# Storing the skewed bias table straight from SBUF in the preparation of a transformer layer, in place of a DRAM-to-DRAM copy within attention

**Trace summary.** How to read it: one execution, slowest core, us unless ns; L and a number is a source line. 1 busy time by engine, 2 the same in 40 slices (tenths; PEclk the granted TensorE clock), 3 DMA queues, 4 the chain that set the end, 5 groups by cost and what they waited for, 6 DMA issues and landing times. The chain is left out here.

```text
span 3651.6 us, 49891 instructions
## 1 busy us (share of the span) xinstructions
PE 3398.9 (93%) x16274; PEld 2695.7 (74%) x16274; DVE 1941.5 (53%) x3088; ACT 1709.4 (47%) x2243; POOL 1937.0 (53%) x1158
## 2 busy tenths in 40 slices
PE   5999999999999999999999489999999999999997
PEld 3666767766766667677676378888888888888886
DVE  2665674765756756747667444433444334443443
ACT  2564674664656746746647433222333223332232
POOL 2675785775766857757758524343343433434331
PEclk9999999999999999999999799999999999999999
DMA  6652453443533524434534411111111111111110
GB/s 181 113 145 73 100 126 86 107 119 85 135 94 79 141 73 108 117 88 106 126 90 97 143 48 41 41 40 40 32 40 40 40 40 32 40 40 41 40 32 17
DMA packets 126946, 290.42 MB, mean 80 GB/s; under 512 B 33808, under 2 KB 58640, under 8 KB 125656
## 3 DMA queue, kind: packets, MB, share of 16 engines
q1 hardware_dynamic: 120988, 268.97, 30.3%
q10 hardware_dynamic: 5776, 19.17, 2.0%
HBM read 165.33 MB, written 36.08 MB: 55 GB/s over the span
## 5 line engine op out<-in xcount | busy, mean ns | idle before, releaser
L476 POOL TENSOR_TENSOR p_lo<-probs,p_hi 120x900 fp32r<-120x900 f32 (+1 forms) x512 | 1087.9, 2140 | 485.0 <-ACT p_hi L549 369.2
L632 DVE CUSTOM_DVE_ANT_0 st<-st,bias 120x900 f32<-120x900 f32 x512 | 562.5, 1105 | 344.0 <-PE st L734 340.2
L647 DVE TENSOR_TENSOR probs<-st,bias 120x900 f32<-120x900 f32 (+1 forms) x512 | 558.3, 1091 | 218.1 <-PE st L757 129.9
L1099 ACT ACTIVATE g<-h_ps,b_col 128x360 f32<-128x360 f32 x320 | 179.5, 561 | 1023.2 <-PE h_ps L1280 1023.2
L546 ACT ACTIVATE probs<-probs 120x900 f32<-120x900 f32 (+1 forms) x512 | 486.1, 949 | 248.9 <-DVE probs L647 246.5
L1177 DVE TENSOR_TENSOR h_lo<-g,h_hi 128x360 fp32r<-128x360 f32 x320 | 192.2, 600 | 747.8 <-ACT h_hi L1104 747.8
L549 ACT ACTIVATE p_hi<-probs 120x900 fp32r<-120x900 f32 (+1 forms) x512 | 490.5, 958 | 49.2 <-ACT probs L546 3.0
L1280 PE MATMUL h_ps<-parts_hi,w_hi 128*128 128x360 f32 x1280 | 418.2, 327 | 4.9 <-issue 4.9
L1280 PE MATMUL h_ps<-parts_hi,w_lo 128*128 128x360 f32 x1280 | 419.3, 328 | 0.0
L1280 PE MATMUL h_ps<-parts_lo,w_hi 128*128 128x360 f32 x1280 | 416.8, 326 | 0.0
L943 POOL TENSOR_TENSOR res<-res,g_row 120x512 f32<-120x512 f32 x117 | 159.7, 1392 | 464.2 <-PE z_ps L1269 446.3
(11 more groups left out here) (99 smaller groups left out, 5352.9 us busy)
## 6 DMA issues: line engine op xcount, KB each, us to landing
bias<-skew SPq DMA_DIRECT2D x256, 210.9 KB, 4.8
w_qk<-qk_weights SPq DMA_DIRECT2D x64, 512.0 KB, 6.0
q_hi<-q_hi SPq DMA_DIRECT2D x128, 225.0 KB, 3.9
x_lo<-x_t SPq DMA_DIRECT2D x32, 450.0 KB, 6.7
k_hilo<-k_padded SPq DMA_DIRECT2D x64, 225.0 KB, 2.8
k_hi<-k_padded SPq DMA_DIRECT2D x64, 225.0 KB, 4.6
k_hilo<-qk_lo SPq DMA_DIRECT2D x64, 225.0 KB, 4.7
q_lom<-qk_lo SPq DMA_DIRECT2D x64, 225.0 KB, 4.9
```

The costliest lines, as they stand in the source:

```text
L476: nc.gpsimd.tensor_tensor(p_lo[0:m, s % LO_RING], probs[0:m, s % FULL_RING], p_hi[0:m, s % HI_RING].bitcast(F32), ALU.subtract).then_inc(l ...
L632: nc.vector.tensor_tensor_reduce(a, a, window(h, TILE, top), 1.0, -3e38, ALU.add, ALU.max, maxima[:, t:t + 1]).then_inc(maxed, 1)
L647: nc.vector.tensor_tensor(halves(probs[0:m, s % FULL_RING, :]), ring[HELD["S", s]][0:m, :, 0:HALF], window(h, m, top), ALU.add).then_inc(b ...
```

**Old kernel.**

| | before |
|---|---|
| median of 3 runs | 3648.24 us |
| lowest to highest | 3642.19 to 3653.36 us |
| the profiled execution, its time | 3653.36 us |
| the profiled execution, its span | 3651.6 us |
| granted TensorE clock, mean | 0.981 |
| busy PE / DVE / ACT / POOL | 3398.9 / 1941.5 / 1709.4 / 1937.0 us |

**Computes.**

```python
B, GH, GW, D = (8, 30, 30, 512)
NH, FF = (8, 2048); DK = D // NH
q = heads(x_seq @ w_q + b_q)
k = heads(x_seq @ w_k + b_k)
v = heads(x_seq @ w_v + b_v)
dist_idx, dir_idx = _spatial_indices(H, W)   # 900 x 900, from the displacement alone
bias = (dist_bias[dist_idx] + dir_bias[dir_idx]).transpose(2, 0, 1)
scores = jnp.einsum('bhid,bhjd->bhij', q, k) / jnp.sqrt(jnp.float32(DK))
attn = jax.nn.softmax(scores + bias[None], axis=-1)
ctx = jnp.einsum('bhij,bhjd->bhid', attn, v)
attn_out = _layer_norm(ctx @ w_o + b_o + x_seq, ln1_g, ln1_b)
h = jax.nn.gelu(attn_out @ w1 + b1, approximate=False)
out = _layer_norm(h @ w2 + b2 + attn_out, ln2_g, ln2_b)
```

**Change tried.** The table is no longer stored as `u`. At the end of its part of `prepare`, SyncE issues 30 stores, one for each column w, each of which reads 63 rows of 30 values from the 8 partitions of `u_sb` and writes them to `skew`, and waits for all 30. The eight DRAM-to-DRAM stores and the waits for them leave `attention`, where the loads of the bias of heads 0, 1 and 2 now follow the first weights directly. Beside this, `w_v` is loaded and split ahead of `x` in `prepare`.

```diff
--- before.py
+++ after.py
@@ -84,12 +84,13 @@
         first_x_landed = sem("first_x_landed")
         u_ready = sem("u_ready")
         u_copied = sem("u_copied")
-        u_stored = sem("u_stored")
+        skew_stored = sem("skew_stored")
         x_hi_done = sem("first_x_hi")
         w_hi_done = sem("w_hi_done")
         w_lo_done = sem("w_lo_done")
         split_stored = sem("split_stored")
         constant_step = sem("constant_step")
+        u_view = u_sb[:, :].rearrange("h (r c) -> h r c", c=UCOLS)
 
         with nc.Block() as block:
             @block.sync
@@ -104,15 +105,18 @@
                                      dram[name][k * P:(k + 1) * P, :].rearrange("p (c n) -> p c n", c=PAIRS))\
                           .then_inc(raw_landed[i], 16)
                 with sp.Fori(0, KC) as k:
+                    sp.dma_start(wv[:, 1, bass.ds(k, 1)].rearrange("p a n -> p (a n)").bitcast(F32),
+                                 dram["w_v"][bass.ds(k * P, P), :]).then_inc(raw_landed[2], 16)
+                with sp.Fori(0, KC) as k:
                     sp.dma_start(x_lo[:, bass.ds(k, 1)].rearrange("p a n -> p (a n)").bitcast(F32),
                                  dram["x_t"][bass.ds(k * P, P), 0:S]).then_inc(first_x_landed, 16)
-                with sp.Fori(0, KC) as k:
-                    sp.dma_start(wv[:, 1, bass.ds(k, 1)].rearrange("p a n -> p (a n)").bitcast(F32),
-                                 dram["w_v"][bass.ds(k * P, P), :]).then_inc(raw_landed[2], 16)
 
                 sp.wait_ge(u_copied, NCH)
-                sp.dma_start(dram["u"], u_sb[:, :]).then_inc(u_stored, 16)
-                sp.wait_ge(u_stored, 16)
+
+                for w in range(GRID):
+                    sp.dma_start(dram["skew"][:, w].rearrange("h (r c) -> h r c", c=GRID),
+                                 u_view[:, :, GRID - 1 - w:2 * GRID - 1 - w]).then_inc(skew_stored, 16)
+                sp.wait_ge(skew_stored, 16 * GRID)
 
             @block.scalar
             def _(act):
@@ -122,11 +126,11 @@
                     for c in range(PAIRS):
                         nc.scalar.activation(qk_split[:, c, i, 0], qk_split[:, c, i, 1].bitcast(F32),
                                              ACT.Copy).then_inc(w_hi_done, 1)
+                act.wait_ge(raw_landed[2], 16 * KC)
+                nc.scalar.activation(wv[:, 0], wv[:, 1].bitcast(F32), ACT.Copy).then_inc(w_hi_done, 1)
                 act.wait_ge(first_x_landed, 16 * KC)
                 for k in range(KC):
                     nc.scalar.activation(x_hi[:, k], x_lo[:, k].bitcast(F32), ACT.Copy).then_inc(x_hi_done, 1)
-                act.wait_ge(raw_landed[2], 16 * KC)
-                nc.scalar.activation(wv[:, 0], wv[:, 1].bitcast(F32), ACT.Copy).then_inc(w_hi_done, 1)
                 act.wait_ge(w_lo_done, 2 * PAIRS)
                 act.dma_start(dram["qk_weights"].rearrange("c p n -> p c n"),
                               qk_split[:, :, :, :, :, :].rearrange("p c i s k n -> p c (i s k n)").bitcast(F32)).then_inc(split_stored, 16)
@@ -145,12 +149,12 @@
                         dve.wait_ge(w_hi_done, n)
                         nc.vector.tensor_tensor(qk_split[:, c, i, 1], qk_split[:, c, i, 1].bitcast(F32),
                                                 qk_split[:, c, i, 0].bitcast(F32), ALU.subtract).then_inc(w_lo_done, 1)
+                dve.wait_ge(w_hi_done, n + 1)
+                nc.vector.tensor_tensor(wv[:, 1], wv[:, 1].bitcast(F32), wv[:, 0].bitcast(F32),
+                                        ALU.subtract).then_inc(w_lo_done, 1)
                 for k in range(KC):
                     dve.wait_ge(x_hi_done, k + 1)
                     nc.vector.tensor_tensor(x_lo[:, k], x_lo[:, k].bitcast(F32), x_hi[:, k].bitcast(F32), ALU.subtract)
-                dve.wait_ge(w_hi_done, n + 1)
-                nc.vector.tensor_tensor(wv[:, 1], wv[:, 1].bitcast(F32), wv[:, 0].bitcast(F32),
-                                        ALU.subtract).then_inc(w_lo_done, 1)
 
             @block.gpsimd
             def _(pool):
@@ -233,7 +237,6 @@
         x_split = sem("x_split")
         wqk_landed = [sem("wq_part_landed"), sem("wk_part_landed")]
         small_landed = sem("small_landed")
-        skew_stored = sem("skew_stored")
         bias_landed = [sem(f"bias_landed{n}") for n in range(BIAS_RING)]
         qk_ready = sem("qk_ready")
         qk_staged = sem("qk_staged")
@@ -343,11 +346,6 @@
             stop = top - S
             return halves(bias[0:rows, h % BIAS_RING, top:(stop if stop >= 0 else None):-1])
 
-        def store_skew(eng, h):
-
-            rows = bass.AP(dram["u"].tensor, h * (UROWS * UCOLS) + GRID - 1, [[UCOLS, UROWS], [-1, GRID], [1, GRID]])
-            eng.dma_start(dram["skew"][h].rearrange("w (r c) -> r w c", c=GRID), rows).then_inc(skew_stored, 16)
-
         def each_image(eng, image):
 
             with eng.Fori(0, images - 1) as b:
@@ -397,16 +395,12 @@
                 load_weights(0, 0)
                 load_weights(1, 0)
                 for h in range(BIAS_RING):
-                    store_skew(sp, h)
-                    sp.wait_ge(skew_stored, 16 * (h + 1))
                     load_bias(h)
                 for i in range(2):
                     sp.wait_ge(qk_ready, i + 1)
                     load_weights(i, 1)
                 pack_upper(0, 0)
                 pack_lower(0, 0)
-                for h in range(BIAS_RING, NH):
-                    store_skew(sp, h)
 
                 def image(b, has_next):
                     for h in range(NH):
@@ -417,9 +411,6 @@
                             pack_upper(b, h + 1)
                         if h % 2 == 0:
                             pack_lower(b, h + 1)
-                        if 0 < h < NH - 2:
-
-                            sp.wait_ge(skew_stored, 16 * NH)
                         if 0 < h < NH - 2 or has_next and h:
                             sp.wait_ge(biased, b * STEPS + TILES * h)
                             load_bias({NH - 2: 2, NH - 1: 0}.get(h, h + 2))
@@ -1321,7 +1312,6 @@
 
 
 def build(nc, dram, images=IMAGES):
-    dram["u"] = nc.dram_tensor("u", (NH, UROWS * UCOLS), F32, kind="Internal").ap()
     with ExitStack() as ctx:
         def sb(name, shape, dt=F32):
             return ctx.enter_context(nc.sbuf_tensor(name, shape, dt))
```

**After the run.** The edit cost 1.7% of the run time.

The kernel became slower: 3710.36 us, median of 4 runs (3707.09 to 3715.37), against 3650.8 us for the kernel before on the same chips; the ratio is 1.0168, 95% interval 1.0145 to 1.0191: a loss of under 2%, but clear of the noise. The profiled execution took 3716.0 us, its span 3714.3 us at the same mean clock of 0.981, against a span of 3651.6 us before: 62.7 us more.

What follows compares the result with a forecast made beforehand. TensorE was taken to bound the kernel (93% busy), with the change acting ahead of it at the preparation's end. Sum: 3648 + 50 - 4 = 3694 us, 8 in 10 within 3670 to 3738; slower 0.91.

Steps and rivals of the forecast that it cites:

- The boundary: End of the preparation: attention begins only there; predicted to move from about 47 us to 90 to 108, TensorE idle throughout.
- The number of rows: Skew stores: 15,120 rows of 120 bytes before and after, so no smaller; eight heads' worth predicted to take 50 to 70 us.
- the later start: Start of attention: preparation ends likeliest at 97 us in place of 47, adding 50 us to the time.
- The share with the weight store: In the preparation: skew stores share the DMA engines with the split-weight store, adding about 8 us.
- The eight-partition rival: Skew stores: reading only eight partitions keeps half the DMA engines busy; stores about 100 us, time near 3740; no separate chance.
- The 4 us that were to come back: In attention: TensorE, busy 8.7 of 10 us amid the old queued stores, regains about 4 us without them.
- Earlier bias rows: In attention: gain nothing, because DVE's first bias addition waits for the scores and not for a bias load.
- the missing trip of u through DRAM: In the preparation: removing the u round trip saves nothing, because it ended under the weight store.
- the exchange of x_t and w_v: In the preparation: moves only work finished before the boundary; no gain counted.

**Why the prediction was right, and what it mis-sized.**

**The main cause.** The change moves 15,120 small row copies from a place where they ran beside attention to a place where every engine waits for them. The preparation ends at about 106.5 us in place of 47, TensorE's first matmul of attention begins 60.2 us later, at 114.66 in place of 54.51, and the kernel takes 59.6 us more. In six variants that changed only how the stores are made, TensorE started 38 to 72 us later than in the kernel before and the time was 35 to 75 us longer, each pair within about 7 us. With the old DRAM-to-DRAM stores merely moved into the preparation the kernel was already 35 us slower.

**The boundary.** The prediction said that attention begins only when the preparation ends, and that TensorE would stand idle throughout the stores. That was right. From 45 us to the boundary no compute engine is busy.

**The number of rows.** The prediction counted 15,120 rows of 120 bytes both before and after, eight stores of 1890 against thirty of 504, and took that for equal work. The count is right and the trace shows all 15,120. It also took the price of the new rows from the old ones: 8.6 us for a head's store alone and 6.3 us queued, so 50 to 70 us for eight heads, and 8 us more for sharing the DMA engines with the split-weight store. Its likeliest end of the preparation, 97 us, gives the stores about 67 us from 30 us on. They took 74.5 us (30.7 to 105.2), and the preparation ended at 106.5 us, within the 90 to 108 allowed. This price is the mis-sized term: the 50 us for the later start measured 59.4. The share with the weight store measured about 10 us in place of 8: in the 21.5 us before that store's last packet only 2603 rows moved, and the other 12,517 took 53.0 us, which is 8.0 us for as many rows as a head has.

**What was luck in it.** The 6.3 us is not what the old rows cost. It divides the time for which five stores occupied the queue, 87.2 to 118.7 us, but the first of their rows moved only at 94.8 us; the 9,450 rows took 25.3 us, 5.1 us a head. In the preparation, after the weight store's last packet, the old stores took 4.7 us a head (13,359 rows in 33.1 us). So the price was too high for the old stores and too low for the new ones, and the first error covered part of the second. Priced by the old rows themselves, eight heads would have been an estimated 41 us (8 times 5.1) and the forecast nearly 20 us lower, further from what was measured. That 97 came so near 106.5 is partly luck.

**Where the extra came from.** The same thirty stores took 56.6 us when they read u from DRAM, and 55.4 us when its eight rows lay on partitions 0, 4, ... 28 of SBUF in place of 0 to 7. So some 19 us of the 74.5 are due to eight neighbouring partitions as the source. The other 10 us over the old stores' 46.7 (56.6 less 46.7, both from DRAM) go with the new shape, thirty stores of 504 rows in place of eight of 1890. The weight store runs beside a part of each, so a check without it: after its last packet the rows moved at 236 a us from the neighbours, 328 from the spread partitions, 318 from DRAM in the new shape and 403 in the old, which for 15,120 rows is again 18 us for the neighbours and 10 for the shape. The number of engines differs little, 8 against 9, read from the 4-byte packets that end each store's part on an engine; what about the shape costs the 10 us, the length of a store, the order of its rows or that one engine, stays open. The issuing queue is not the cause: with the stores shared between two queues, 3749 packets moved in 15 us, as with one. That agrees with the Trainium skill, DMA: Bandwidth & Descriptors, section Issuing engines are not separate DMA queues, which says that all issuers end on the same 16 engines.

**The eight-partition rival.** The prediction named the danger of a source on only eight partitions, and gave it 100 us of stores and a time near 3740, on the ground that half of the DMA engines would be busy. The sign was right and the reason was not. By those 4-byte packets the new stores do use 8 engines each, but the old ones used 9. And with each store cut into two of four partitions, 4 engines to a store, the rate fell only from 250 to 213 packets a us. What the runs show instead is that the rate depends on which partitions of SBUF hold the data. The Trainium skill, SBUF — State Buffer, section Door 1: The DMA port swizzle, says that partitions 0 to 3 share one DMA port and 4 to 7 another, while the set 0, 4, ... 28 reaches eight. The trace agrees in direction: 250 packets a us from the neighbours, 333 from the spread set. It does not show that the ports are the mechanism: stores that each read only partitions 0 to 3 or only 4 to 7 moved 213 packets a us, far more than half of 250, though two of them may have been under way at once. By the page's 27 GB/s a port two ports would carry an estimated 54 GB/s; the rows of 120 bytes reached 30 GB/s and rows of 360 bytes 41, so bytes alone are not the limit there, and what a port does with short rows stays open.

**The 4 us that were to come back.** The prediction took TensorE's 8.7 busy us of 10, amid the old stores, for their cost. With the stores gone and the DMA engines idle the same work shows 8.86 of 10, the next 20 us show 9.14 and 9.00 of 10 in both kernels, and from its first matmul to the feed-forward attention took 2071.2 us against 2068.9. The dip belongs to the order of the work and is there without the stores. This returned term and the size of the stores were off by 4 and 9 us with the same sign; together they are most of the 16 us between 3694 and 3710.

**What was to give nothing.** Earlier bias rows, the missing trip of u through DRAM and the exchange of x_t and w_v were said to be worth nothing. The first agrees with the unchanged length of attention. For the second, SyncE in the kernel before had finished the trip of u and still waited 12.9 us at the end of the preparation. The exchange was not run by itself; the trace shows the split-weight store issued at 34.67 us after and 34.74 before, so it did not move the issue of the store that ended the preparation before.

**What to carry to other kernels.**

Before moving a DMA ahead of a stage boundary, ask what waits at the boundary: transfers that cost nothing beside a busy TensorE cost, in front of it, all by which they outlast the other waits there (59.4 us of the 74.5 here), even if a DRAM round trip is saved. Price a store of many short rows by a row of the same source and shape, since the count of rows alone missed by more than half here (46.7 against 74.5 us); and price it by the time in which its rows move, not by the time for which it holds the issuing queue (25.3 against 31.5 us for five stores). And read a dip in TensorE's busy share against the same work without the suspected neighbour before promising to get it back.

**What the hardware showed beside this.**

- The place of a short-row source within SBUF counts: eight adjacent partitions gave 250 packets a us, the same rows on every fourth partition 333, and a DRAM source in the same shape 305.
- A second issuing queue added nothing: 3749 packets in 15 us with one queue and with two.
- Three times longer rows from the adjacent partitions raised the traffic only from 30 to 41 GB/s.
- The DMA share (the mean busy share of the 16 DMA engines) is not a measure of free engines: the same thirty stores, each ended by 8 completion packets of 4 bytes, showed 0.25, 0.49 and 0.70 by source alone, and one busy stretch with the rows on every fourth partition shows 1.07.
